# Three repeated mixer layers written out as straight code on TensorE, ScalarE and VectorE

### What does this kernel compute?

```python
def _forward(x, ...):
    for i in range(DEPTH):            # DEPTH = 4; x is 3125 x 256, FF = 1024, 8 heads of 32
        h = _layernorm(x, ln1_g[i], ln1_b[i])
        q = softmax(split(h @ Wq[i]) * scale, axis=-1)
        k = softmax(split(h @ Wk[i]) * scale, axis=-2)   # over all tokens
        v = split(h @ Wv[i])
        context = einsum('bhnd,bhne->bhde', k, v)
        x = x + einsum('bhnd,bhde->bhne', q, context) @ Wo[i] + bo[i]
        h = _layernorm(x, ln2_g[i], ln2_b[i])
        x = x + (gelu(h @ W1[i] + b1[i]) @ W2[i] + b2[i])
    return x
```

### Which lines change?

On PE, ACT and DVE the loop over l becomes a Python loop. The program of each of these engines then holds three copies of `layer(l)` and `keys(l + 1)`, with l a constant in each. The inner loop over groups 1 and 2 stays in every layer, as do the loops on SyncE and GpSimd. Instructions that work on data, their order on each engine and all semaphore counts are the same.

```diff
@@ -875 (ACT)
-            with act.Fori(0, L - 1) as l:
+            for l in range(L - 1):
                 layer(l)
                 keys(l + 1)
             layer(L - 1, final=True)
@@ -1463 (DVE)
-            with dve.Fori(0, L - 1) as l:
+            for l in range(L - 1):
                 layer(l)
                 keys(l + 1)
             layer(L - 1, final=True)
@@ -2042 (PE)
             keys(0, first=True)
-            with pe.Fori(0, L - 1) as l:
+            for l in range(L - 1):
                 layer(l)
                 keys(l + 1)
             layer(L - 1, final=True)
```

### What did one profiled run look like?

One profiled execution on the slowest core, in us unless ns is written; L12 is line 12 of the kernel. 1 busy time (PEld: TensorE's weight loads), 2 busy tenths in 40 slices (PEclk: granted clock), 3 DMA queues, 4 the chain that ended last, 5 costly groups with the idle time before them and its releaser, 6 DMA issues.

```text
span 1706.4 us, 36082 instructions
## 1 busy us (share of the span) xinstructions
PE 1446.1 (85%) x11853; PEld 1169.2 (69%) x11853; DVE 1216.5 (71%) x3717; ACT 804.4 (47%) x1817; POOL 672.4 (39%) x817
## 2 busy tenths in 40 slices
PE   4876678999888899998979999897999888479995
PEld 3654458877766677876657887665888777457764
DVE  7456768888576788875768887577777758737774
ACT  6555534444453555443534444453444421146772
POOL 2000055445500345443004555500555523528896
PEclk9859979999999899999979999998999997579998
DMA  5000242112211111122102222300224332464541
GB/s 135 1 25 25 86 143 64 57 55 59 64 41 51 38 57 56 53 61 75 51 7 58 63 59 61 93 10 1 63 63 109 90 47 68 109 197 109 143 110 28
DMA packets 70810, 114.57 MB, mean 67 GB/s; under 512 B 20290, under 2 KB 50822, under 8 KB 70648
## 3 DMA queue, kind: packets, MB, share of 16 engines
q0 software_dynamic: 33936, 68.55, 14.6%
q1 hardware_dynamic: 36712, 43.97, 8.9%
HBM read 97.25 MB, written 17.78 MB: 67 GB/s over the span
## 4 chain that ended last, share of the span: by engine, by line
PE 55%; DVE 21%; ACT 11%; issue 9%; DVEq 1%; POOL 1%; DMA 0%; ACTq 0%; POOLq 0%; SPq 0%
PE PA L1643 24%; PE PH L1643 15%; PE PC L1935 3%; ACT HFB L781 2%; PE PH L1950 1%; ACT HHB L778 1%; DVE ZN L994 1%; DVE HLB L1180 1%; DVE HLB L1596 1%; PE PT L1812 1%; PE PC L1755 1%; PE PT L1713 1%; DVE VL L1100 1%; ACT HFB L746 1%; PE PT L1791 1%
## 5 line engine op out<-in xcount | busy, mean ns | idle before, releaser
L640 POOL DMA_INDIRECT GB<-node_table,IB x400 | 394.6, 987 | 90.1 <-issue 70.5
L1643 PE MATMUL PH<-Z2B,W1H 128*128 128x250 f16 (+2 forms) x1536 | 350.2, 316 | 27.0 <-DVE Z2B L1171 16.7
L638 POOL TENSOR_TENSOR PPAD<-PPAD 128x1 f32<-128x1 f32 x200 | 47.8, 239 | 615.1 <-PE PC L1935 605.9
L1643 PE MATMUL PA<-W2H,HHB 128*125 128x256 f16 (+1 forms) x928 | 254.3, 274 | 1.1 <-ACT ZN L938 0.5
L1643 PE MATMUL PA<-W2H,HLB 128*125 128x256 f16 (+1 forms) x928 | 253.7, 273 | 0.0
L1643 PE MATMUL PA<-W2L,HHB 128*125 128x256 f16 (+1 forms) x928 | 253.7, 273 | 0.0
L1643 PE MATMUL PH<-Z2B,W1L 128*128 128x375 f16 (+2 forms) x768 | 242.2, 315 | 0.0
L1643 PEld LDWEIGHTS PH<-Z2B,W1H 128*128 128x128 f16 x1536 | 142.0, 99 | 116.7 <-issue 29.9
L767 ACT ACTIVATE Z2B<-PT 128x250 f16<-128x250 f32 x100 | 34.4, 379 | 365.5 <-PE PT L1812 365.3
L778 ACT ACTIVATE HHB<-PH,B1C 128x375 f16<-128x375 f32 (+1 forms) x320 | 168.0, 525 | 73.4 <-PE PH L1643 72.3
L1180 DVE TENSOR_TENSOR HLB<-HFB,HHB 128x375 f16<-128x375 f32 (+1 forms) x320 | 150.9, 482 | 27.6 <-ACT HFB L781 27.5
(11 more groups left out here) (311 smaller groups left out, 3486.7 us busy)
## 6 DMA issues: line engine op xcount, KB each, us to landing
AB<-in_L_ffn_w SPq DMA_DIRECT2D x8, 1024.0 KB, 9.1
ZB<-in_L_ffn_w SPq DMA_DIRECT2D x8, 1024.0 KB, 8.6
GB<-node_table,IB POOLq DMA_INDIRECT x400, 2.8
SW<-in_L_mix_W SPq DMA_DIRECT2D x4, 1024.0 KB, 8.4
HHB<-in_L_mix_W SPq DMA_DIRECT2D x4, 1024.0 KB, 5.5
dispatched<-OH POOLq DMA_DIRECT2D x16, 249.9 KB, 6.0
QTB<-dispatched SPq DMA_DIRECT2D x8, 451.5 KB
X<-in_x SPq DMA_DIRECT2D x5, 560.0 KB
```

The lines of the kernel that those rows point to most:

```text
L638: pool.tensor_tensor(PPAD[:, 2 + q:3 + q], PPAD[:, 0:1], PPAD[:, 1:2], ALU.add)
L640: pool.indirect_dma_start(out=GB[:, s, i, :], out_offset=None, in_=TAB, in_offset=bass.IndirectOffsetOnAxis(ap=IB[:, 2 * q + i:2 * q + i + ...
L1643: ins = pe.matmul(o, st(a, c), mv(b, c), start=(start and n == 0), stop=(stop and n == 3 * k - 1), **kw)
```

### What were the times without the change?

| what | value |
|---|---|
| time, median of 3 runs | 1709.53 us (1707.42 to 1710.19) |
| the profiled execution's own time | 1708.43 us |
| its span | 1706.4 us |
| PE / DVE / ACT / POOL busy | 85% / 71% / 47% / 39% of the span |
| mean granted TensorE clock | 0.935 |
| instructions run | 36082 |
| chain that ended last, by engine | PE 55%, DVE 21%, ACT 11%, issue 9% |
| instruction fetch, two queues | 1.46 MB and 0.60 MB, 0.5% of 16 DMA engines |

### Did it help?

The kernel now needs 0.67% less time.

The changed kernel takes 1697.27 us (1697.04 to 1698.42) against 1709.53 us: ratio 0.9933, 95% interval 0.991 to 0.9955. Its profiled span is 1696.6 us (before 1706.4), its mean granted clock 0.952 (0.935), and 34390 instructions run where 36082 did. The two means say nothing of the change. They differ mostly in the first 229 us, ahead of layer 0, where the clock averages 0.96 in one trace and 0.85 in the other and the stretch is equally long in both; two other executions of the changed kernel have 0.937 and 0.936 and are no slower. The traced execution took 1698.42 us, the longest of the three, so the traces show 10.0 of the 12.3 us between the medians.

What follows compares the result with a forecast made beforehand. Nothing overlaps between two layers, so PE's time there is paid in full. Two turns at about 5.2 us (10.5 us) plus 1.5 us for constants take 12 us off 1709.5: 1697.5 us, range 1689 to 1704 us.

Steps and rivals of the forecast that it cites:

- the loop's two turns back: Between layers, last context product to line 1122: PE's pauses of 3.62 and 3.07 us go, saving about 5.2 us per turn.
- all three loops have to go: At the turns between layers ACT and DVE wait for PE or turn back themselves, so removing the gap needs all three.
- the clock behind the pause: Behind the gap between layers the granted clock averages 0.69, so the mid part's matmuls run nearer the lower level.
- Waits on constants: Over about 900 us of bodies and keys, constants instead of register sums save 0 to 5 us, likeliest 1.5.
- The inner loop's turns stay and give nothing: The inner loop over groups 1 and 2 keeps its turns in every layer, with no gain from them.
- Straight code that arrives late: Three straight copies could arrive late while GpSimd gathers: 0.5 us at some thirty places, 1715 us; chance of slower 0.05.

### Why was the prediction right, and which steps missed?

**The main cause of the gain is that the code of the next layer no longer has to be waited for at the loop's two turns back.** The prediction said that PE stands 3.62 and 3.07 us at these turns with nothing to wait for, right behind the last product of the keys (the context product, line 1755), and that the stretch from there to the last-but-one step of the layer's mid part (line 1122) would shrink by about 5.2 us per turn, 10.5 us in all. It shrank from 10.25 and 10.20 us to 5.03 us each, 10.4 us in all, where the profiled span as a whole fell by 9.8 us and the medians lie 12.3 us apart.

*That it is the turn and not the constants in the waits.* With straight code whose waits still compared with register sums the kernel took 1697.99 us, ratio 0.9935 (0.9918 to 0.9951), and both stretches were 5.13 us. That is the gain of the turns without a single constant; the kernel equals the changed one in time because it has no pause of 3.35 us in layer 0 (below).

*That it is the wait for code and not the branch.* With all three loops kept and only their closing branches announced ahead of time, the pauses fell from 3.62 and 3.07 us to 0.27 and 0.20 us and the stretches to 5.57 and 5.50 us; PE's branch itself, with the loop and the register waits in place, took 0.38 and 0.34 us instead of 3.84 and 3.29 us. That kernel as a whole was not faster (1713.09 us against 1710.11 us), as it paused 1.76 and 3.04 us behind the loop's exit and ran more stretches at a lower clock. The Trainium skill (Runtime: NRT & Kernel Launch, Instruction fetch mechanics) says that code ahead is fetched in sequence and that a taken branch to a target outside the two blocks held makes the engine wait for a fetch; the traces agree, with 3.07 to 3.62 us for the turn of a loop that is far longer than that (2442 matmuls and as many weight loads in one turn of PE).

*That PE's loop alone is not enough.* The prediction said that all three loops have to go, since DVE and ACT turn at the same moment. With PE's loop alone written out, 2.10 us of pause reappeared on DVE, the stretches stayed at 7.24 and 6.99 us, and the kernel took 1713.35 us, slower than before (1709.07 us). That shows it for DVE; whether ACT's loop has to go was not tested.

*That the pause costs more than itself through the clock.* In the 11 us from the start of the pause the granted clock was 0.69 before and is 1.00 now, where 2.4 GHz is 1 and 1.2 GHz is half; PE does 96 matmuls in them instead of 48. The prediction called that the clock behind the pause, but the 11 us hold the pause; from its end to line 1122 the clock averaged 0.65. A chain of six products there took 1.28 us and takes 0.66 us now. The pauses themselves were 6.7 us of the 10.4 us.

*Waits on constants: about the size forecast, and a term that was left out.* The numbers that the waits compare with are no longer worked out from a register, and the prediction gave that 0 to 5 us, likeliest 1.5 us. Outside the two turns and one group that became slower, the mixer fell by 4.3 us; with straight code and register sums that rest fell by only 0.8 us. Not all of the 3.5 us between the two is the constants: the kernel with register sums ran group 4 of layers 1 and 2 at a clock of 0.96 instead of 1.00 and the keys of layer 2 at 1.00 instead of 0.97, which costs it some 1.4 us more than it gives. That leaves about 2 us for the constants, an estimate from single traces. In layer 3's keys, where no clock differs (64.31 us before, 63.94 us with registers, 63.41 us with constants), they give 0.5 us. The other 2 us or so of the 4.3 us came without them, 1.0 us of it in group 0 of layer 1, right behind the first turn; that group gained as much with the loop kept and its branch announced (64.07 to 62.87 us). The prediction had no term for that.

*"The inner loop's turns stay and give nothing": this step failed.* They cost. DVE's inner loop over the two middle groups, which the change did not touch, now pauses 3.35 us at its turn in layer 0, and the group takes 52.23 us instead of 47.50 us. Behind the pause the clock fell, so that the loss is 4.7 us for a pause of 3.35 us. Writing out the outer loop moved the inner loop's code. When the same loop was placed so that its 298 instructions lay in two blocks of 256, the pause was gone (47.53 us); when it was placed so that they reached into a third, all three of these layers paused 3.4 to 3.6 us at the turn, one of them 3.02 us at the loop's entry too, and the kernel took 1710.22 us, the whole gain lost. That the time forecast, 1697.5 us, stands so close to the 1697.27 us measured is luck in part. By the traces the gain is 10.4 + 4.3 - 4.7 = 10.0 us and not 10.5 + 1.5 = 12 us: the loss was missed, a part of the 4.3 us made up for it, and the medians lie 1.1 us above the traced execution (before) and 1.15 us below it (after).

*Straight code that arrives late.* The prediction named that as the way to a slower kernel, at 1715 us; its thirty places of 0.5 us on top of the forecast make 1712.5 us. In the changed kernel's mixer no such pause of over 1 us appears on the chain; the one it got, 3.35 us, is at a turn of a loop that stayed. The instruction queues moved 1.36 and 0.49 MB, less than the 1.46 and 0.60 MB of before.

*What stays open.* Placing the inner loop in two blocks took the pause of layer 0 away and yet left the kernel at 1697.68 us. Beside the 4.7 us won there and 1.7 us in group 4 of layer 0, it lost 2.0 us each in the keys of layers 1 and 3, which ran at a clock of 0.97 instead of 1.00, 1.4 us in entering three loops by an added branch, and 1.2 us behind the mixer. Why the clock fell in these stretches in one kernel and not in the other stays open, and with one trace of each kernel it is not shown that the stretches stay where they are from one execution to the next.

### What carries over to other kernels?

A turn back of a long loop is to be read in the trace as "issue" behind the loop's last instruction, and priced to the point where the engines are in step again, with the clock that follows: here 5.2 us a turn for a pause of 3 to 3.6 us. Look at every engine that turns at that moment: with PE's loop alone written out the pause came back on DVE. After code is written out or inserted, look at the turns of the loops that stay: their length against the blocks of 256 instructions, and where they now lie, can give back a third of the gain (here 4.7 of 14.7 us).

### What did the runs show of the hardware that was not expected?

- The same loop of the same 298 instructions turns free or with 3.4 to 3.6 us of pause, by where its code lies: no pause in any layer with its first instruction at slot 16 of a block of 256, a pause in all three layers at slot 230. A shorter body, of 219 instructions, turns without it at slot 230 too. The Trainium skill (Runtime: NRT & Kernel Launch, Instruction fetch mechanics) has instructions arrive in blocks of 256, two of them held on most engines; the pattern agrees with it.
- Announcing the closing branch takes the pause from the turns (0.27 us left), and in the one kernel that does so pauses stand behind the exit (1.76 us on PE, and 3.04 us on DVE later), which without it had been free.
- Stretches of some 40 to 65 us with the same matmuls run at a granted clock of 0.96 or 0.97 in one kernel and at 1.00 in another, for 1.5 to 1.7 us of PE time and up to 2.0 us of the stretch each. They stood in different places from kernel to kernel, though PE's own work was the same; with PE's loop alone written out they and the first groups of two layers at 0.88 cost more than the 6.2 us won at the turns.
